# A graph-attention and quantised-FFN kernel: value products with stacked high and low parts, and another order of work on four engines

## The chip, the cores and the metric

The kernel runs on one core of a Trainium2 chip. A core has five engines that run their own instruction queues in order and meet at semaphores: TensorE (PE, matmuls), VectorE (DVE), ScalarE (ACT), GpSimd (POOL) and SyncE (SP, which here only issues DMAs). The metric is the device time of one execution in microseconds (us); smaller is better.

## What is computed

The input has 384 rows (nodes) of 1024 features. In short:

```
y  = layernorm(x)
q  = y @ wq.T + bq ;  k = y @ wk.T + bk ;  v = y @ wv.T + bv
q2 = q @ wiq.T + biq ; k2 = k @ wik.T + bik ; v2 = v @ wiv.T + biv     # 16 heads of 64
mask[n, m] = softplus(weight of the edge's type) where there is an edge, the diagonal filled, else -inf
attn = softmax(q2 @ k2.T / 8 + mask) ;  o = attn @ v2
x = x + o @ wo.T + bo
z = fake_quant(layernorm(x))                  # one scale over the whole tensor, 8 bits
h = fake_quant(silu(z @ w_gate.T) * (z @ w_up.T))   # 352 wide, weights quantised by row
x = x + h @ w_down.T
```

The matrix products of the first half need more precision than one pass of TensorE gives. So each operand is split into a high part (rounded to the matmul's type) and a low part (the rest), and a product is three matmuls: high by high, high by low, low by high.

## The kernel before

**Stages.** All tiles have 128 partitions; N = 384 rows are NT = 3 tiles, F = 1024 features are KT = 8 tiles. The weights come as 56 units of 128x1024, in the order V, V2, Q, Q2, K, K2, WO, eight each, through a ring of four buffers (`raw`, RING = 4). ACT makes the high part of a unit (`w_hi`, `high_part`, L806), POOL or DVE the low part (`w_lo`, `low_part`, L411 and L1005); POOL takes the units 0 to 7 (POOL_FIRST = 8), 42 to 51 and 55, DVE the others. The high part of unit u waits until TensorE is done with unit u-4.

**Front.** The rows are normalised, TensorE turns them in six blocks (L526), ACT copies each block to `xT_hi` (L830), DVE takes the rest as `xT_lo` (L1050). The first V unit waits for both. `project_unit` then runs 24 matmuls of 384 columns in each unit; ACT and DVE take its result with the bias (`yT_hi` L858, `yT_lo` L1069). Beside it DVE looks for edges that are overridden by a later one (`find_doubles`), and TensorE turns the answer for `alive`.

**Edges.** From there POOL scatters the 6144 edges to four arrays in HBM (`layers`), in 48 indirect DMAs (L455), and loads the four arrays back (L463). DVE merges them in the K stage (`classes`, L1191 to L1199), picks the four types (L1107), and POOL adds them into `mask` (L471). DVE's queue in the K stage holds, unit by unit, the low part of the weights of two units ahead, `yT_lo`, and a piece of this.

**Attention** runs in 16 slots, one per head s. TensorE's order in a slot: half a unit of K2 (12 matmuls, up to slot 10) or blocks of the output projection (`first_rows`, from slot 11), `turn_probs(s)` (9 transposes, waits for `pT_lo` of head s-1), `scores(s+2)` (6 matmuls, waits for the masked maxima of head s+1), `values(s-1)` (9 matmuls, into one PSUM bank, waits for `output_tail(s-2)`). ACT: `k2_head` in even slots (L864, two halves), `probs_head(s)` (pT_hi, L929), `exponentials(s+2)` (L871, three), `high_part` in the slots 1, 3, 5, 7 and 8 to 11 (`split_in_slot`), `output_head(s-1)` (L934). DVE: `k2_tail` (L1141), `masked_max(s+2)` (L1092, three), `probs_tail(s)` (pT_lo, L1214), `inverse_sums(s+2)`, `output_tail(s-1)` (L1220). POOL normalises the probabilities (L481). The pages and the trace print q2, o_hi and o_lo as `q`, k2_hi as `k_hi`, v2 as `v`.

**End.** After the output projection the second layer norm, a maximum over everything (DVE; `top_as_row` and `spread_top` carry it over the partitions by TensorE), gate and up projections in bf16, a second such maximum, the down projection and the store. `keep_warm` runs matmuls whose result nobody reads. `spread_scales` turns the row scales of the down weights with 16 fp32 matmuls (L721).

Order is written out by hand in each engine's program.

Of the kernel before, what the change touches and what calls it, by code (L numbers as in the profile page):

```python
# [5 lines left out]
P = 128  # L6
# [9 lines left out]
RING = 4  # L16
# [16 lines left out]
POOL_FIRST = 8  # L33
# [5 lines left out]
def gnn_ffn(nc, x, weights, bias_cols, bo, edge_cols, edge_rows, type_weights, clips, w_gate_up, w_down, layers, out):  # L39
# [14 lines left out]
    with ExitStack() as ctx:  # L54
# [87 lines left out]
        v2_hi = sb("v2_hi", [P, NT, F], F32R)  # L142
        v2_lo = sb("v2_lo", [P, NT, F], F32R)
# [29 lines left out]
        layers_landed = sem("layers_landed")  # L173
# [72 lines left out]
        ROW_GROUPS = (slice(0, 2 * P), slice(2 * P, 3 * P))  # L246
# [20 lines left out]
        def turns_to(j):  # L267

            return sum(2 if kind == "gate_up" else 4 for kind, _ in FFN_JOBS[:j + 1])

# [103 lines left out]
        def _(pool):  # L374
# [40 lines left out]
            for u in range(3):  # L415
                low_part(u)
# [10 lines left out]

            for u in range(3, POOL_FIRST):
                low_part(u)

            pool.wait_ge(norm_ready, NT - 1)
            pool.wait_ge(bo_landed, 16)
            for m in range(NT):
                pool.tensor_tensor(rows[:, m, :], rows[:, m, :], bo_all[:], ALU.add).then_inc(residual_ready, 1)
# [26 lines left out]
            for g in range(LAYERS):  # L461
                pool.wait_ge(written[g], 16 * (EC // LAYERS))
                pool.dma_start(layer_rows[g][:].bitcast(I32),  # L463
                               layers[g][0:N * N, :].rearrange("(m p n) o -> p m (n o)", p=P, n=N)) \
                    .then_inc(layers_landed, 16)
# [12 lines left out]
            def normalise(h):  # L478
                for m in range(NT):
                    pool.wait_ge(inv_ready, NT * h + m + 1)  # L480
# [29 lines left out]
        def _(pe):  # L510
# [5 lines left out]

            pe.wait_ge(ident_ready, 1)
            for n in range(2 * NT):
                m, c = n // 2, n % 2
                if m < NT - 1:  # L520
# [8 lines left out]
            def project_unit(p, i):  # L529
# [8 lines left out]
                for k in range(KT):  # L538
                    if p == V and i == 0 and k % 4 == 0:
                        pe.wait_ge(xT_ready, 2 * NT if k else 2 * NT - 1)  # L540
                    if p == Q2 and i == 0 and k > KT - RING:
# [3 lines left out]
                               k == 0, k == KT - 1)  # L545
                mm.then_inc(unit_done, 1)
# [50 lines left out]
            for i in range(KT):  # L597
                project_unit(V, i)
# [23 lines left out]
            def values(h):  # L622

                first = h // 2 * 2 * D
                width = D * (1 + h % 2)
# [3 lines left out]
                for c in range(NT):  # L629
                    mm = three(bank[VALUES_BANK][0:width, 0:N], v2_hi[:, c, first:first + width],  # L630
                               v2_lo[:, c, first:first + width], pT_hi[h % 2][:, c, :], pT_lo[h % 2][:, c, :],
                               c == 0, c == NT - 1)
# [128 lines left out]
            for q, n in enumerate(TURN_ORDER):  # L761
                c, m = n // NT, n % NT
                pe.wait_ge(xq_ready, q + 1)
                for t in range(IT):
                    if q == 0:
                        pe.wait_ge(x_rounded, ACT_PIECES.index(1) + 1 if t == IT - 1 else 1)
                    if q == 0 and t == 1:
                        pe.wait_ge(third_rounded, 1)
                    if n == 2:
                        pe.wait_ge(gates_used, t + 1)  # L770
                    mm = gate_up(0, t, range(4 * c, 4 * c + 4), slice(m * P, (m + 1) * P))
                    if n in (4, 5):
                        mm.then_inc(gates_done, 1)
                if n == 4:
                    for t in range(IT):
                        if t != 1:
                            pe.wait_ge(x_rounded, len(ACT_PIECES) - (t == 0))
                        gate_up(1, t, range(KT), ROW_GROUPS[0]).then_inc(ups_done, 1)
            for t in range(IT):
                pe.wait_ge(ups_used, t + 1)  # L780
                gate_up(1, t, range(KT), ROW_GROUPS[1]).then_inc(ups_done, 1)
            pe.wait_ge(spread_ready, 2)
            keep_warm(8, SPREAD_BANKS[1])
            top_as_row(1)
            spread_top(1)
            keep_warm(8, SPREAD_BANKS[1])
# [12 lines left out]
        def _(act):  # L799
# [89 lines left out]
            for i in range(KT):  # L889
                h = i // RING  # L890
                high_part(unit(V2, i) + AHEAD)
                if i % RING == RING - 1:
                    for m in range(NT):
# [4 lines left out]
                        act.activation(v2_hi[:, m, h * HALF:(h + 1) * HALF], bank[V2_BANKS[h][m]], ACT.Copy) \  # L898
# [38 lines left out]
            for s in range(HEADS):  # L937
                if k2_of_slot(s) is not None:
                    k2_head(k2_of_slot(s))
                probs_head(s)  # L940
                if s + 2 < HEADS:
# [3 lines left out]
                if s:  # L945
                    output_head(s - 1)
# [21 lines left out]
            def sigmoids(g):  # L968
                for t in range(IT):
                    act.wait_ge(gates_done, IT * g + t + 1)  # L970
                    act.activation(gate_s[:, t, ROW_GROUPS[g]], bank[GATE_UP_BANKS[0][t]][:, ROW_GROUPS[g]], ACT.Sigmoid,
                                   scale=act_scale[:, 0, t:t + 1]).then_inc(gate_sigmoid, 1)

            sigmoids(0)
            for b in range(2):
                act.wait_ge(spread_done, b + 1)
                act.activation(spread[:, b * HALF:(b + 1) * HALF], bank[SPREAD_BANKS[b]], ACT.Copy).then_inc(spread_ready, 1)
            sigmoids(1)
# [463 lines left out]
```

## Time and profile before

| | |
|---|---|
| Time, median of 3 runs | 342.85 us (342.31, 342.85, 346.12) |
| The profiled execution, its own time | 347.19 us |
| its span, first to last instruction | 345.2 us |
| mean granted TensorE clock in it | 0.991 of 2.4 GHz |
| TensorE busy | 321.4 us |
| DVE, ACT, POOL busy | 256.3, 174.2, 181.8 us |

Matmuls are pipelined: the printed duration of one (0.34 us) is about twice the distance to the next. What counts is the distance between starts. The times in rows are us from the span's start.

### The profile page before, as it was taken

To read this page: it belongs to the slowest core of one execution; us is meant where nothing else is said; L and a number is where in the kernel's file an instruction comes from. 1 tells how busy PE (TensorE), PEld (TensorE's weight loads), DVE (VectorE), ACT (ScalarE), POOL (GpSimd) and SP (SyncE) were. 2 spreads that over 40 slices of the span, in tenths; PEclk is the share of its full clock that TensorE was granted. 3 is DMA by queue.
4 is the path that set the end of the run, shared out by engine and by line. 5 is a ranking of instruction groups with operands and counts; after the bars stand their busy time and mean duration, and the time that the engine had idled before them with its cause. 6 is when DMAs were issued, how large, how long until landed. Compare 5 with 4: busy or idle time off the path is not lost.

```text
span 345.2 us, 5249 instructions
## 1 busy us (share of the span) xinstructions
PE 321.4 (93%) x1884; PEld 297.4 (86%) x1885; DVE 256.3 (74%) x475; ACT 174.2 (50%) x288; POOL 181.8 (53%) x179
## 2 busy tenths in 40 slices
PE   0798999999999999999699999999999999999982
PEld 0698998888999999999699998999999878889761
DVE  4899999768477767961999376877687764668686
ACT  2932653242433355553133687779789862513610
POOL 6499794767677767600078634464467850110004
PEclk9999999999999999999899999999999999999998
DMA  7767737584928585797243461430335300000004
GB/s 301 255 227 245 236 132 229 120 319 87 302 101 180 208 217 159 160 234 291 82 136 120 143 183 28 106 90 23 103 108 167 94 30 0 3 0 2 0 2 182
DMA packets 28312, 48.37 MB, mean 140 GB/s; under 512 B 13712, under 2 KB 18688, under 8 KB 28288
## 3 DMA queue, kind: packets, MB, share of 16 engines
q1 hardware_dynamic: 23984, 40.92, 37.9%
q10 hardware_dynamic: 2096, 4.72, 4.4%
q0 software_dynamic: 2208, 2.42, 3.2%
q8 instruction: 15, 0.25, 0.3%
q14 instruction: 9, 0.07, 0.1%
HBM read 38.58 MB, written 3.96 MB: 123 GB/s over the span
## 4 chain that ended last, share of the span: by engine, by line
PE 46%; DMA 16%; POOL 12%; DVE 12%; issue 9%; ACT 4%; POOLq 0%; DVEq 0%; ACTq 0%
PE psum L513 11%; PE psum L514 11%; PE psum L515 11%; DMA layer<-staged 11%; POOL layer L455 7%; PE psum L618 5%; DMA picked<-layer 4%; POOL w_lo L411 2%; DVE w_lo L1005 2%; PE psum L593 2%; PE psum L594 2%; PE psum L757 2%; DVE ffn_out L1380 1%; DVE pT_lo L1214 1%; ACT probs L871 1%
## 5 line engine op out<-in xcount | busy, mean ns | idle before, releaser
L513 PE MATMUL psum<-xT_hi,w_hi 128*128 128x384 f32 x192 | 65.4, 341 | 4.9 <-DVE w_lo L1005 2.9
L806 ACT ACTIVATE w_hi<-raw 128x1024 fp32r<-128x1024 f32 x56 | 58.5, 1053 | 21.5 <-PE psum L515 15.8
L455 POOL DMA_INDIRECT layer<-staged x48 | 55.4, 1155 | 24.4 <-issue 9.7
L514 PE MATMUL psum<-xT_lo,w_hi 128*128 128x384 f32 x192 | 65.2, 340 | 0.0
L515 PE MATMUL psum<-xT_hi,w_lo 128*128 128x384 f32 x192 | 65.2, 339 | 0.0
L411 POOL TENSOR_TENSOR w_lo<-raw,w_hi 128x1024 fp32r<-128x1024 f32 x19 | 48.7, 2574 | 25.7 <-ACT w_hi L806 21.6
L1005 DVE TENSOR_TENSOR w_lo<-raw,w_hi 128x1024 fp32r<-128x1024 f32 x37 | 49.5, 1345 | 7.6 <-ACT w_hi L806 7.3
L481 POOL TENSOR_SCALAR probs<-probs,row_inv 128x384 f32<-128x384 f32 x48 | 27.5, 590 | 38.0 <-DVE row_inv L1101 38.0
L858 ACT ACTIVATE yT_hi<-psum,bias 128x384 fp32r<-128x384 f32 x24 | 14.0, 583 | 60.4 <-PE psum L515 60.4
L513 PE MATMUL psum<-yT_hi,w_hi 128*128 128x384 f32 x128 | 43.1, 337 | 0.0
L515 PE MATMUL psum<-yT_hi,w_lo 128*128 128x384 f32 x128 | 43.0, 336 | 0.0
L514 PE MATMUL psum<-yT_lo,w_hi 128*128 128x384 f32 x128 | 43.0, 336 | 0.0
L513 PEld LDWEIGHTS psum<-xT_hi,w_hi 128*128 128x128 f32 x192 | 36.6, 191 | 5.8 <-DVE w_lo L1005 3.2
L515 PEld LDWEIGHTS psum<-xT_hi,w_lo 128*128 128x128 f32 x192 | 36.7, 191 | 0.0
L514 PEld LDWEIGHTS psum<-xT_lo,w_hi 128*128 128x128 f32 x192 | 36.5, 190 | 0.0
L871 ACT ACTIVATE probs<-probs,neg_max 128x384 f32<-128x384 f32 x48 | 29.0, 607 | 2.6 <-DVE neg_max L1092 2.2
L1092 DVE CUSTOM_DVE_ANT_0 probs<-psum,mask 128x384 f32<-128x384 f32 x48 | 24.2, 554 | 6.8 <-PE psum L594 6.4
L471 POOL TENSOR_TENSOR mask<-mask,picked 128x1152 f32<-128x1152 f32 x4 | 14.4, 3599 | 26.2 <-DVE picked L1107 26.2
L513 PEld LDWEIGHTS psum<-yT_hi,w_hi 128*128 128x128 f32 x128 | 24.1, 188 | 0.4
L514 PEld LDWEIGHTS psum<-yT_lo,w_hi 128*128 128x128 f32 x128 | 24.1, 188 | 0.0
L515 PEld LDWEIGHTS psum<-yT_hi,w_lo 128*128 128x128 f32 x128 | 24.1, 188 | 0.0
L1214 DVE TENSOR_TENSOR pT_lo<-psum,pT_hi 128x1152 fp32r<-128x1152 f32 x16 | 21.6, 1353 | 3.2 <-ACT pT_hi L929 3.2
(167 smaller groups left out, 679.1 us busy)
## 6 DMA issues: line engine op xcount, KB each, us to landing
raw<-weights SPq DMA_DIRECT2D x56, 512.0 KB, 4.3
ffn_raw<-w_gate_up ACTq DMA_DIRECT2D x6, 512.0 KB
layer<-picked SPq DMA_DIRECT2D x3, 576.0 KB, 7.1
rows<-x_rows SPq DMA_DIRECT2D x3, 512.0 KB, 4.1
k_hi<-k_hi SPq DMA_DIRECT2D x16, 96.0 KB, 2.8
k_lo<-k_lo SPq DMA_DIRECT2D x16, 96.0 KB, 2.5
ffn_raw<-w_down ACTq DMA_DIRECT2D x4, 352.0 KB
out_rows<-rows SPq DMA_DIRECT2D x5, 256.0 KB, 2.0
```

What stands on the lines that cost most here:

```text
L411: pool.tensor_tensor(w_lo[:, r, :], raw[r][:], w_hi[:, r, :].bitcast(F32), ALU.subtract) \
L455: pool.indirect_dma_start(layers[g], bass.IndirectOffsetOnAxis(ap=staged[b][:, 0, g:g + 1], axis=0), staged[b][:, 1, g:g + 1], None).then_ ...
L481: pool.tensor_scalar(probs[h % 2][:, m, :], probs[h % 2][:, m, :], row_inv[:, h % 2, m:m + 1], 1.0, ALU.mult, ALU.mult).then_inc(probs_rea ...
L513: pe.matmul(out_ap, a_hi, b_hi, start=first, stop=False)
L514: pe.matmul(out_ap, a_hi, b_lo, start=False, stop=False)
L515: return pe.matmul(out_ap, a_lo, b_hi, start=False, stop=last)
L618: mm = pe.transpose(bank[3 + c][:, m * P:(m + 1) * P], probs[h % 2][:, m, c * P:(c + 1) * P], ident[:])
L806: act.activation(w_hi[:, r, :], raw[r][:], ACT.Copy).then_inc(hi_split, 1)
L871: act.activation(probs[b][:, m, :], probs[b][:, m, :], ACT.Exp, bias=neg_max[:, b, m:m + 1], scale=-1.0, accum_out=row_sum[:, b, m:m + 1]) ...
L1005: dve.tensor_tensor(w_lo[:, r, :], raw[r][:], f32(w_hi[:, r, :]), ALU.subtract).then_inc(lo_split, 1)
L1092: dve.tensor_tensor_reduce(out=probs[b][:, m, :], in0=bank[m][:, 0:N], in1=mask[:, m, :], scale=-SCALE, scalar=3.0e38, op0=ALU.add, op1=AL ...
L1214: dve.tensor_tensor(pT_lo[h % 2][:], psum[:, 3:3 + NT, 0:N], f32(pT_hi[h % 2][:]), ALU.subtract) \
```

## The change

**Values.** `v2` now holds, for each pair of heads, four quarters of 64 columns side by side: high of the even head, low of the even head, low of the odd head, high of the odd head. For the heads 0 to 9 (`SIDE_BY_SIDE`), `values` loads high and low of a head as one 128-column operand and runs it over `pT_hi` and `pT_lo`: 2 matmuls for each of three tiles, not 3. One half of the bank then holds what comes from the high part, the other what comes from the low part; DVE adds the other half in a second instruction of `output_tail`. The product of low by low, left out before, is in it now.

**Slots.** DVE runs `probs_tail(s)` ahead of `masked_max(s+2)`, and `output_tail(s-1)` ahead of `inverse_sums(s+2)`, which is now one reciprocal over three tiles. ACT runs `output_head(s-1)` ahead of `exponentials(s+2)`.

**Front.** TensorE runs 26 matmuls without use once the first rows have landed, and 8 more after the first two turned blocks. The first V unit runs as `first_unit`: 8 matmuls that need `w_hi` and `xT_hi` alone, 8 with `w_lo`, 8 with `xT_lo`. POOL makes the low parts of units 0 to 8 before it prepares the edges, and the three additions of `bo` to the rows go from POOL to DVE (V2 units 0, 2, 4).

**Edges.** DVE waits for each of the four arrays by itself: for two in K unit 0, for the others in K unit 1.

**End.** `spread_scales` goes from ahead of the first `top_as_row` to behind the up projections; six `keep_warm` matmuls stand there, not three. The gates are computed over all 384 rows before the ups, so sigmoid, gate and up products come in pieces of 384 columns (the last up in 256 and 128).

The core of the diff:

```diff
-POOL_FIRST = 8
+POOL_FIRST = 9
...
+            def warm_up(count):
+
+                for _ in range(count):
+                    pe.matmul(bank[0][:, 0:2 * P], ident_b[:], ones[:].bitcast(BF16), start=True, stop=True)
...
+            pe.wait_ge(x_landed[0], 16)
+            warm_up(26)
...
+            def first_unit():
+
+                blocks = [slice(k * P, (k + 1) * P) for k in range(KT)]
+                pe.wait_ge(hi_split, 1)
+                for k in range(KT):
+                    if k % 4 == 0:
+                        pe.wait_ge(xT_hi_ready, 2 * NT if k else 2 * NT - 1)
+                    pe.matmul(bank[0][:, 0:N], w_hi[:, 0, blocks[k]], xT_hi[:, k, :], start=k == 0, stop=False)
...
+                    if h in SIDE_BY_SIDE:
+                        both = quarters[:, 2 * e * D:2 * (e + 1) * D]
+                        pe.matmul(bank[VALUES_BANK][:, 0:N], both, pT_hi[e][:, c, :], start=c == 0, stop=False)
+                        mm = pe.matmul(bank[VALUES_BANK][:, 0:N], both, pT_lo[e][:, c, :], start=False, stop=c == NT - 1)
...
                 probs_head(s)
+                if s:
+                    output_head(s - 1)
                 if s + 2 < HEADS:
                     exponentials(s + 2)
                 if split_in_slot(s) is not None:
                     high_part(split_in_slot(s))
-                if s:
-                    output_head(s - 1)
...
+                if i in (0, 2, 4):
+                    if i == 0:
+                        dve.wait_ge(norm_ready, NT - 1)
+                        dve.wait_ge(bo_landed, 16)
+                    dve.tensor_tensor(rows[:, i // 2, :], rows[:, i // 2, :], bo_all[:], ALU.add).then_inc(residual_ready, 1)
...
-                    dve.wait_ge(layers_landed, 16 * LAYERS)
-                    dve.tensor_tensor(picked[0][:], picked[0][:], picked[1][:], ALU.max)
+                    dve.wait_ge(layers_landed[0], 16)
+                    dve.wait_ge(layers_landed[1], 16)
...
+                if h in SIDE_BY_SIDE:
+                    step(ins)
+                    ins = dve.tensor_tensor(o_lo[a, h // 2, :], bank[VALUES_BANK][other, 0:N], rest, ALU.add)
...
+                probs_tail(s)
                 if s + 2 < HEADS:
                     masked_max(s + 2)
-                probs_tail(s)
+                if s:
+                    output_tail(s - 1)
                 if s + 2 < HEADS:
                     inverse_sums(s + 2)
-                if s:
-                    output_tail(s - 1)
...
             pe.wait_ge(ffn_turned, 16 * turns_to(len(FFN_JOBS) - 1))
             for n in TURN_ORDER:
                 c, m = n // NT, n % NT
                 if n == 2:
-                    pe.wait_ge(diagonals_ready, KT)
-                    spread_scales(0)
-                    pe.wait_ge(var_ready, 2 * NT)
-                    spread_scales(1)
-                    keep_warm(3, TOP_ROW_BANKS[0])
+                    keep_warm(6, TOP_ROW_BANKS[0])
...
+            pe.wait_ge(diagonals_ready, KT)
+            spread_scales(0)
+            spread_scales(1)
+            pe.wait_ge(gates_used, 2)
+            keep_warm(2, GATE_UP_BANKS[0][1])
             top_as_row(1)
             spread_top(1)
-            keep_warm(8, SPREAD_BANKS[1])
+            keep_warm(9, GATE_UP_BANKS[0][1])
```

What ACT's queue holds in an odd slot and the even slot behind it, before (slots 3 and 4; q_0 is o_hi):

```order
L929 ACTIVATE pT_hi<-psum 128x1152 [waits probs_turned]
L871 ACTIVATE probs,row_sum<-probs,neg_max 128x384 [waits scored] x3
L806 ACTIVATE w_hi<-raw 128x1024 [waits unit_done,w_landed1]
L934 ACTIVATE q_0<-psum,bias 64x384 [waits values_done]
L864 ACTIVATE k_hi<-psum,bias 64x384 [waits unit_done]
L864 ACTIVATE k_hi<-psum,bias 64x384
L929 ACTIVATE pT_hi<-psum 128x1152 [waits probs_turned]
L871 ACTIVATE probs,row_sum<-probs,neg_max 128x384 [waits scored] x3
```

The same slots of the changed kernel:

```order
L962 ACTIVATE pT_hi<-psum 128x1152 [waits probs_turned]
L967 ACTIVATE q_0<-psum,bias 64x384 [waits values_done]
L904 ACTIVATE probs,row_sum<-probs,neg_max 128x384 [waits scored] x3
L839 ACTIVATE w_hi<-raw 128x1024 [waits unit_done,w_landed1]
L897 ACTIVATE k_hi<-psum,bias 64x384 [waits unit_done]
L897 ACTIVATE k_hi<-psum,bias 64x384
L962 ACTIVATE pT_hi<-psum 128x1152 [waits probs_turned]
L967 ACTIVATE q_0<-psum,bias 64x384 [waits values_done]
```

Between a slot's pT_hi and its exponentials now stands the high part of the output before.

DVE's queue in an odd slot, before (q_1 is o_lo):

```order
L1092 ISA probs,neg_max<-psum,mask 128x384 [waits probs_turned,scores_done]
L1092 ISA neg_max 128x1
L1092 ISA probs,neg_max<-psum,mask 128x384 [waits probs_turned,scores_done]
L1092 ISA neg_max 128x1
L1092 ISA probs,neg_max<-psum,mask 128x384 [waits probs_turned,scores_done]
L1092 ISA neg_max 128x1
L1214 TENSOR_TENSOR pT_lo<-psum,pT_hi 128x1152 [waits pT_hi_ready]
L1101 RECIPROCAL row_inv<-row_sum 128x1 [waits exp_ready] x3
L1220 SCALAR_TENSOR_TENSOR q_1<-psum,bias,q_0 64x384 [waits o_hi_ready]
```

and of the changed kernel:

```order
L1253 TENSOR_TENSOR pT_lo<-psum,pT_hi 128x1152 [waits pT_hi_ready]
L1125 ISA probs,neg_max<-psum,mask 128x384 [waits probs_turned,scores_done]
L1125 ISA neg_max 128x1
L1125 ISA probs,neg_max<-psum,mask 128x384 [waits probs_turned,scores_done]
L1125 ISA neg_max 128x1
L1125 ISA probs,neg_max<-psum,mask 128x384 [waits probs_turned,scores_done]
L1125 ISA neg_max 128x1
L1260 SCALAR_TENSOR_TENSOR picked<-psum,bias,q_0 64x384 [waits o_hi_ready]
L1265 TENSOR_TENSOR q_1<-psum,picked 64x384 [waits dve_step]
L1132 RECIPROCAL row_inv<-row_sum 128x3 [waits exp_ready]
```

pT_lo has moved from behind the three masked maxima to ahead of them. In the K stage, DVE's queue around K unit 1 is now as follows; the merges with the third and fourth array stand behind the low part of the weights (the row that waits for hi_split) of K unit 3, ahead of which it waited for all four before:

```order
L1102 SCALAR_TENSOR_TENSOR yT_lo<-psum,bias,yT_hi 128x384 [waits y_hi_ready]
L1231 TENSOR_TENSOR classes<-classes,picked 128x1152 [waits layer_landed2]
L1233 TENSOR_TENSOR classes<-classes,picked 128x1152 [waits layer_landed3,dve_step]
L1038 TENSOR_TENSOR w_lo<-raw,w_hi 128x1024 [waits hi_split,dve_step]
```

## Rows read from the trace of the kernel before

**Rows 1.** The page, part 1: busy us, share of the span, instructions.

```profile
PE 321.4 (93%) x1884; PEld 297.4 (86%) x1885; DVE 256.3 (74%) x475; ACT 174.2 (50%) x288; POOL 181.8 (53%) x179
```

**Rows 2.** Timeline of TensorE in the front: start, us, engine, line, operation, tiles [idle before].

```profile
9.66 1.94 PE L526 MATMUL psum<-ident,normed 128*128 128x128 f32 x8 [9.66 <-ACT normed L816]
...
16.35 0.41 PE L513 MATMUL psum<-xT_hi,w_hi 128*128 128x384 f32 x1 [1.01 <-DVE xT_lo L1050]
```

**Rows 3.** Timeline of ACT in the front.

```profile
14.88 1.09 ACT L830 ACTIVATE xT_hi<-psum 128x512 fp32r<-128x512 f32 x2 [0.26 <-PE psum L526]
```

**Rows 4.** Waits of TensorE: engine and line waited for, us in total, times, longest.

```profile
PE psum L513 <- POOL w_lo L411: 1.1, 1, 1.1
```

**Rows 5.** Timelines of DVE and POOL at the end of the V stage.

```profile
48.41 2.18 DVE L1005 TENSOR_TENSOR w_lo<-raw,w_hi 128x1024 fp32r<-128x1024 f32 x1
...
54.39 1.21 DVE L1005 TENSOR_TENSOR w_lo<-raw,w_hi 128x1024 fp32r<-128x1024 f32 x1
...
43.76 9.09 POOL L434 TENSOR_TENSOR rows<-rows,bo_all 128x1024 f32<-128x1024 f32 x3
```

**Rows 6.** Timelines of DVE, TensorE and ACT in the K stage.

```profile
163.20 1.36 DVE L1191 TENSOR_TENSOR picked<-picked 128x1152 f32<-128x1152 f32 x1 [5.97 <-DMA picked<-layer]
...
167.14 0.44 PE L513 MATMUL psum<-xT_hi,w_hi 128*128 128x384 f32 x1 [2.86 <-DVE w_lo L1005]
...
164.32 0.58 ACT L858 ACTIVATE yT_hi<-psum,bias 128x384 fp32r<-128x384 f32 x1 [1.76 <-PE psum L515]
...
173.17 0.59 ACT L858 ACTIVATE yT_hi<-psum,bias 128x384 fp32r<-128x384 f32 x1 [7.32 <-PE psum L515]
```

**Rows 7.** A stretch of it: busy us by engine (instructions), granted clock, DMA.

```profile
169.00:170.00 1.00, 1.00 (x4) 1.00 (x4) 0.96 (x2) 0.00 (x0) 0.00 (x0) 0.50 0.78 307
```

**Rows 8.** Timeline of TensorE in slot 3 and the start of slot 4.

```profile
220.63 1.14 PE L618 MATMUL psum<-ident,probs 128*128 128x128 f32 x9
...
222.65 0.33 PE L513 MATMUL psum<-pT_hi,v_hi 128*64 128x384 f32 x1
...
224.20 0.34 PE L513 MATMUL psum<-yT_hi,w_hi 128*128 128x384 f32 x1
...
226.29 1.14 PE L618 MATMUL psum<-ident,probs 128*128 128x128 f32 x9
```

**Rows 9.** Timeline of ACT in the attention slots 0, 10 and 14.

```profile
205.71 1.14 ACT L929 ACTIVATE pT_hi<-psum 128x1152 fp32r<-128x1152 f32 x1
206.95 0.62 ACT L871 ACTIVATE probs<-probs,neg_max 128x384 f32<-128x384 f32 x1
...
260.46 1.18 ACT L864 ACTIVATE k_hi<-psum,bias 64x384 fp32r<-64x384 f32 x2 [0.19 <-PE psum L515]
...
262.98 0.62 ACT L871 ACTIVATE probs<-probs,neg_max 128x384 f32<-128x384 f32 x1 [0.17 <-DVE neg_max L1092]
...
264.79 1.04 ACT L806 ACTIVATE w_hi<-raw 128x1024 fp32r<-128x1024 f32 x1
...
280.11 1.14 ACT L929 ACTIVATE pT_hi<-psum 128x1152 fp32r<-128x1152 f32 x1 [0.89 <-PE psum L618]
```

**Rows 10.** Timeline of DVE in slots 0 and 14.

```profile
206.34 0.56 DVE L1092 CUSTOM_DVE_ANT_0 probs<-psum,mask 128x384 f32<-128x384 f32 x1
...
281.28 1.36 DVE L1214 TENSOR_TENSOR pT_lo<-psum,pT_hi 128x1152 fp32r<-128x1152 f32 x1 [1.42 <-ACT pT_hi L929]
```

**Rows 11.** The chain that ended last, in order of time: start, us on it, what.

```profile
207.87 1.28 DVE pT_lo L1214
```

**Rows 12.** Groups by line: tiles, shapes, count | busy us, mean ns | idle before.

```profile
L1220 DVE SCALAR_TENSOR_TENSOR q<-psum,bias,q 64x384 fp32r<-64x384 f32 x16 | 9.9, 616 | 13.5 <-ACT q L934 13.4
```

**Rows 13.** Timelines of TensorE and DVE around the first maximum of the end.

```profile
317.86 1.95 PE L721 MATMUL psum<-diagonals,ones 128*128 128x128 f32 x16
...
320.13 0.27 PE L728 MATMUL psum<-ident,top 128*1 128x128 f32 x1
...
318.90 0.17 DVE L1287 TENSOR_REDUCE top<-extremes 128x1 f32<-128x14 f32 x1
```

More of the change, by code:

```diff
@@ L172, in gnn_ffn @@
         written = [sem(f"written{g}") for g in range(LAYERS)]
-        layers_landed = sem("layers_landed")
+        layers_landed = [sem(f"layer_landed{g}") for g in range(LAYERS)]
         picked_ready = sem("picked_ready")
@@ L414, in _ @@
             pool.wait_ge(norm_last_ready, 1)
-            for u in range(3):
+            for u in range(POOL_FIRST):
                 low_part(u)
@@ L595, in scores @@
                         .then_inc(scores_done, 1)
-            for i in range(KT):
+            first_unit()
+            for i in range(1, KT):
                 project_unit(V, i)
@@ L622, in values @@
             def values(h):
-                first = h // 2 * 2 * D
-                width = D * (1 + h % 2)
+                e, pair = h % 2, h // 2
                 if h:
@@ L759, in gate_up, with gate_piece @@
                 return mm
-            for q, n in enumerate(TURN_ORDER):
-                c, m = n // NT, n % NT
+            def gate_piece(t, q):
+                c, m = TURN_ORDER[q] // NT, TURN_ORDER[q] % NT
                 pe.wait_ge(xq_ready, q + 1)
-                for t in range(IT):
[L765 to L778, printed above, removed]
@@ new lines, in _ @@
+            for q in range(GATES_BY_PIECE):
+                for t in range(IT):
+                    gate_piece(t, q)
+            for t in range(IT):
+                for q in range(GATES_BY_PIECE, 2 * NT):
+                    mm = gate_piece(t, q)
+                mm.then_inc(gates_done, 1)
+            for t, b, group in UPS:
+                if b == GATE_UP_BANKS[0][0]:
+                    pe.wait_ge(gates_used, 1)
+                for k in range(KT):
+                    mm = pe.matmul(bank[b][:, group], gate_upT[:, k, 1, t * P:(t + 1) * P], xqT[:, k, group],
+                                   start=(k == 0), stop=(k == KT - 1))
+                mm.then_inc(ups_done, 1)
@@ L1352, in _ @@
             gates(0)
-            for t in range(IT):
-                ups(0, t)
-            largest(10, 0, slice(0, IT))
             gates(1)
-            ups(1, 0)
-            ups(1, 1)
-            largest(10 + IT, 1, slice(0, IT - 1))
-            ups(1, IT - 1)
-            step(largest(10 + 2 * IT - 1, 1, slice(IT - 1, IT)))
-            dve.tensor_reduce(top[:, 1:2], top[:, 10:10 + 2 * IT], AX.X, ALU.max).then_inc(top_ready, 1)
+            ups(0)
+            gates(2)
+            largest(0)
@@ L1363, in _ @@
+            ups(1)
+            largest(1)
+            ups(2)
+            largest(2)
+            ups(3)
+            step(largest(3))
+            dve.tensor_reduce(top[:, 1:2], top[:, 10:10 + len(UPS)], AX.X, ALU.max).then_inc(top_ready, 1)
             top_of_row(1)
```

124 lines of the change are left out of this document (68 added, 56 removed).

## The prediction

> **What bounds the kernel now.** I read the page's busy shares first: TensorE is busy 93% of the span [rows 1], so time is won where its work shrinks or its waits go, and lost where it is made to wait. Next its waits: in the front it waits for the turned input (1.01 us) [rows 2] and for a low part of weights from POOL (1.1) [rows 4], and in the K stage 2.86 us for a low part from DVE, which itself stood 5.97 us waiting for the edge arrays [rows 6]. That third wait costs more than it says. ACT's copies of the units K2 and K3 of that stage start 8.85 us apart (164.32 and 173.17) [rows 6]; a unit is 24 matmuls of 0.172 us, from nine matmuls in 1.55 us [rows 8], so 4.1 us. The wait costs 4.7 us: 3.0 of standing still and 1.7 because the granted clock is at 0.50, its 1.2 GHz level, in the stretch behind it [rows 7]. In attention a slot of TensorE lasts 5.66 us (220.63 to 226.29) without a gap [rows 8]; it is the bound there, with ACT close behind.
>
> **The change, part by part.** The sum is made against the profiled execution, 347.19 us.
>
> *Values.* Ten heads lose three matmuls each: 30 x 0.172 = 5.2 us of TensorE, slots 1 to 10 shrink from 5.66 to 5.14. This is a gain only where TensorE stays the bound. DVE gets ten more instructions of at most 0.62 us [rows 12], behind the masked maxima, where DVE has room. Nothing is taken for them: the next values product needs them some 2.7 us after pT_lo, and TensorE's wait for that (under 1 us) is smaller than the one that comes next. If that cover were gone they would cost up to 10 x 0.7 = 7 us; this end is kept.
>
> *The slots' new order.* This is the term that decides. Before, ACT made pT_hi(s), went straight on to exponentials(s+2), and DVE had done their masked maxima meanwhile: the row of slot 10 shows a wait of 0.17 us only [rows 9]. Now DVE makes pT_lo(s) first, which waits for pT_hi(s), and the maxima of s+2 stand behind it. ACT's exponentials wait for them, and pT_hi(s+1) stands behind the exponentials in ACT's queue. So a ring closes over both engines, once a slot:
> - pT_hi to pT_lo: 280.11 to 281.28, 1.17 us [rows 9, 10];
> - pT_lo to the first maximum: 1.28 [rows 11];
> - first maximum to first exponential: 206.34 to 206.95, 0.61 [rows 9, 10];
> - three exponentials: 262.98 to 264.79, 1.81 [rows 9].
>
> Together 4.87 us. ACT's other work is in the ring too: the high part of weights, 1.04, in eight slots, and k2_head, 1.18, in the slots 2, 4, 6, 8 and 10 [rows 9]. Only output_head fits into ACT's gap. From pT_hi(0) to pT_hi(14) that is 14 x 4.87 + 8 x 1.04 + 5 x 1.18 = 82.4 us. Before, it is 280.11 - 205.71 = 74.4 [rows 9]. **Plus 8.0 us**, and the 5.2 us that TensorE no longer needs turn into waiting: the ring takes 5.9 us a slot, TensorE 5.14. Hand-over delays may add 0.1 a slot (+1.4); a ring whose links overlap by 0.1 gives back as much. TensorE's half units of K2 wait for k2_tail as well, but then end about when pT_lo does.
>
> *Front.* Eight transposes take 1.94 us, 0.24 each [rows 2]; in attention nine take 1.14 [rows 8]. So TensorE starts slow, and the 26 useless matmuls, in time that it spends waiting, make the transposes about twice as fast. ACT's copies then follow one another at 0.54 [rows 3] without the waits of about 0.25 before them: some 0.9 us. The first unit starts after five copies instead of after the last xT_lo: 0.9 more. Its successor needs POOL's low part, which follows ACT; I take 1.6 of the 1.8. The 1.1 of [rows 4] goes too, since POOL no longer prepares edges between two low parts. **Minus 2.8** (bounds 1.1 and 3.2). The additions of bo cost DVE 3 x 1.21 in V2 beside TensorE's work. One stands ahead of `alive`, which starts the scatter; but a low part ahead of it has moved to POOL, and DVE's low part at 48.41 took 2.18 us while POOL made these additions, against 1.21 at 54.39 without them [rows 5]. So I let the scatter start 3 us earlier, in step with TensorE. The Trainium skill ("SBUF — State Buffer", the section on ports) says that a GpSimd instruction and a DVE instruction with two SBUF inputs exclude each other; by that rule, with which the rows agree, the move is no loss.
>
> *K stage.* DVE makes the low part of K3 before it waits for the third and fourth array. The fourth lands at 163.2 [rows 6]; two merges of 1.36 and a low part of 1.21 later K4 has its weights, at about 165.8, and TensorE wants them at 164.15 + 4.15 = 168.3. The wait goes, with its slow clock: **minus 4.7**. What is late next are the low parts of K6 and K7, by my count with about 1 us in hand; the lower bound is a gain of 3.
>
> *End.* The maximum is there at 318.90 + 0.17 = 319.07, TensorE turns it at 320.13, after the scales and three matmuls [rows 13]: minus 1.0. The scales come back ahead of the second maximum, 1.8 us, where DVE's work on the ups covers all but some 0.3: **minus 0.7** (0 to 1.2).
>
> Sum: 347.2 + 8.0 - 2.8 - 4.7 - 0.7 = **347.0 us** for an execution like the profiled one: no change against it.
>
> **Against the median.** The runs are 342.31, 342.85 and 346.12, and the profile 347.19: two pairs some 4 us apart. The K wait of 4.7 us hangs on when scattered DMAs land, and is the one piece that can come and go by that much; everything else that the sum touches is compute. I take it that the two runs near 342.5 don't have it, or only a little. Then they have nothing to win there, and the changed kernel lands at 347 in all runs: 342.85 + 8.0 - 2.8 - 0.7 = 347.35 without the K term, 347.0 by the other way. I predict 346.8. A measurement of this kernel can tell about 1% from no change, 3.4 us.
>
> **Rivals.**
> - *Forecast* (chance 0.60): the ring, 346.8, own range 344.5 to 349.5.
> - *The offset is the profile's own* (0.17): the two runs near 342.5 have the K wait too, and lose it. The same sum on the median gives 342.85 - 0.2 = 342.7. For it: one number cannot say which; against it: the run of 346.12.
> - *TensorE stays the bound* (0.12): the ring doesn't close, as the maxima slip in during pT_hi or the links overlap. Then values give their 5.2 us: 347.2 - 5.2 - 2.8 - 4.7 - 0.7 = 333.8, up to 338 if ACT's 4.75 us a slot get in the way. It decides where the ring falls under 5.14 us a slot, from 5.9. For it: before, the two engines kept up. Against it: the queues are in order, and the printed order leaves no way around.
> - *The clock falls in attention* (0.11): TensorE now has gaps of about 1 us in each slot. Behind the gap of 2.86 us the clock fell, and it cost 1.7 us [rows 6, 7]; after the 1.01 us of the front it did not [rows 2]. If it fell in every second slot, seven times 1.7 less the 0.7 a slot that it would have waited anyway: 347 + 5 = 352. The Trainium skill ("TensorE: Matmul & The Clock Gate", "A second HAM failure mode") tells of a kernel whose short gaps between groups of matmuls made the clock swing; by it this would happen. The trace has no such case.
>
> **How the numbers follow.** Slower by over 1% is above 346.3: just over half of the forecast (0.37 of 0.60) and the clock (0.11): 0.48. Faster by over 1%, below 339.4: the third rival, 0.11. Within 1%: 0.41. The range takes in the second rival and most of the forecast, 342.3 to 350; it leaves out 0.12 below and some 0.08 above.
>
> **What would show it.** pT_hi to pT_hi about 4.9 us in an even slot and 7.1 in an odd one of the first eight (5.66 both before); ACT's exponentials waiting for DVE's maxima, and these for pT_hi; TensorE with some 8 to 10 us of waits for pT_lo, o_lo and k_lo. The first V unit at 14.5, `alive` near 52.5, no wait and no 0.50 clock in the K stage, the first maximum turned when it is made. I am wrong if slots last 5.2 us or less, or if waits of TensorE turn up in K or V2.

## The result, and the profile after

The changed kernel takes 352.7 us (median of 349.66 to 352.82), the kernel before 344.5 beside it: a ratio of 1.0239, interval 1.0137 to 1.0341. That it is slower is clear of noise, that it is so by over 2% is not. 346.8 was forecast. The profiled execution took 352.65 us, its span is 350.9 us, its mean granted clock 0.983 of 2.4 GHz. Busy times, as in [rows 1]:

```profile
PE 323.9 (92%) x1871; PEld 297.9 (85%) x1871; DVE 259.9 (74%) x451; ACT 173.4 (49%) x285; POOL 174.1 (50%) x177
```

TensorE has 13 instructions fewer and is busy 2.5 us longer: some of its matmuls ran slowly.

**Ahead of attention the times are as forecast.** TensorE's timeline in the front, beside [rows 2]:

```profile
9.45 1.09 PE L537 MATMUL psum<-ident,normed 128*128 128x128 f32 x8 [0.53 <-ACT normed L849]
...
14.41 1.63 PE L564 MATMUL psum<-xT_hi,w_hi 128*128 128x384 f32 x8 [0.54 <-ACT xT_hi L863]
```

The eight transposes take 1.09 us, not 1.94; the first unit starts at 14.41 (forecast 14.5). `alive` is there at 52.0 (forecast near 52.5, before 55.5). The K stage has no wait and the clock at 1.00. But POOL's last load of an edge array also starts some 10 us sooner than before (138.35 is the start of two, the second at about 139.1), and DVE merges the arrays without a wait (from the timelines of POOL and DVE):

```profile
138.35 1.50 POOL L465 DMA_DIRECT2D picked<-layer  x2
...
158.08 1.35 DVE L1231 TENSOR_TENSOR classes<-classes,picked 128x1152 f32<-128x1152 f32 x1
159.46 1.36 DVE L1233 TENSOR_TENSOR classes<-classes,picked 128x1152 f32<-128x1152 f32 x1
```

In the kernel before the last load was this one, and DVE had to wait for it:

```profile
148.96 0.75 POOL L463 DMA_DIRECT2D picked<-layer  x1 [3.67 <-DMA layer<-staged]
```

The first copy of turned probabilities, `pT_hi`(0), starts at 197.79, and did at 205.71 [rows 9]: 7.9 us earlier, where front and K stage together were put at 7.5.

**Attention is not.** ACT's timeline, the copies `pT_hi` of the heads 0 to 4 and 14, and an exponential between them:

```profile
197.79 1.14 ACT L962 ACTIVATE pT_hi<-psum 128x1152 fp32r<-128x1152 f32 x1
...
202.64 1.11 ACT L962 ACTIVATE pT_hi<-psum 128x1152 fp32r<-128x1152 f32 x1
...
205.65 0.62 ACT L904 ACTIVATE probs<-probs,neg_max 128x384 f32<-128x384 f32 x1 [1.05 <-DVE neg_max L1125]
...
209.59 1.13 ACT L962 ACTIVATE pT_hi<-psum 128x1152 fp32r<-128x1152 f32 x1
...
216.88 1.14 ACT L962 ACTIVATE pT_hi<-psum 128x1152 fp32r<-128x1152 f32 x1 [2.36 <-PE psum L644]
...
223.87 1.13 ACT L962 ACTIVATE pT_hi<-psum 128x1152 fp32r<-128x1152 f32 x1
...
286.60 1.11 ACT L962 ACTIVATE pT_hi<-psum 128x1152 fp32r<-128x1152 f32 x1
```

From head 0 to head 14 that is 88.8 us; before it was 74.4 [rows 9], and 82.4 was forecast. The ring is there: 4.85 us from head 0 to 1, 6.95 to head 2 (forecast 4.9 and 7.1), and exponentials that wait for the maxima. But from head 2 to 3 it takes 7.29 us, not 4.87, and there ACT waits 2.36 us for TensorE. TensorE's waits say for whom:

```profile
PE psum L515 <- POOL w_lo L421: 9.2, 4, 2.8
...
PE psum L644 <- DVE pT_lo L1253: 2.9, 5, 1.3
```

Four times the half unit of K2 at L515 waits for a low part of weights from POOL, in the slots 3, 5, 7 and 9. The chain that ended last shows how that low part came to be late (start, us, what):

```profile
206.09 0.47 DVE probs L1125
206.56 0.01 DVE neg_max L1125
206.56 0.54 DVE picked L1260
207.10 0.02 issue
207.12 0.56 DVE q L1265
207.68 0.10 DVE row_inv L1132
207.78 0.08 issue
207.86 1.71 POOL probs L483 x3
209.57 2.32 POOL w_lo L421
211.89 0.04 issue
211.94 0.45 PE psum L515
```

The masked maxima, the two instructions of the output's tail and the inverse of the row sums come one after the other on DVE; POOL normalises three tiles, and only then makes the low part. (The last exponential, which the inverse needs as well, ends at about the same time as the tail.) `rest` of the tail is printed as `picked`, `o_lo` as `q`. Behind three of the four waits TensorE runs at half speed. Windows around the four waits (columns: window, us, busy time and instructions of PE, PEld, DVE, ACT, POOL, granted clock, DMA share, GB/s):

```profile
211.00:218.00 7.00, 6.06 (x29) 5.97 (x30) 3.89 (x10) 3.35 (x8) 2.59 (x4) 0.76 0.47 131
225.00:232.00 7.00, 5.79 (x27) 5.75 (x28) 4.14 (x10) 3.32 (x9) 2.86 (x4) 0.76 0.49 133
239.00:246.00 7.00, 5.50 (x35) 5.46 (x36) 5.10 (x11) 3.92 (x10) 3.15 (x4) 1.00 0.44 131
253.00:260.00 7.00, 6.81 (x33) 6.72 (x34) 3.86 (x11) 3.98 (x8) 3.79 (x5) 0.76 0.48 131
```

In three of them the clock went down to 0.50, the 1.2 GHz level, for about 3 us. Where it did, the next `pT_hi` came 7.29, 7.29 and 7.27 us behind the last; in the window from 239, with a wait as long (2.13 us) and the clock up, 5.72 us. From head 14 to the span's end it is 64.3 us, before 65.1: 0.8 less, 0.7 was forecast.

### The profile page after: what moved, and what is told of

It is laid out like the page before. It is cut to its first block, busy times and chain, and to the rows that moved or that the text cites. A ratio compares the mean times of both kernels' runs of the same rounds, so it can differ in the third digit from the quotient of the medians.

```text
span 350.9 us, 5200 instructions
## 1 busy us (share of the span) xinstructions
PE 323.9 (92%) x1871; PEld 297.9 (85%) x1871; DVE 259.9 (74%) x451; ACT 173.4 (49%) x285; POOL 174.1 (50%) x177
## 4 chain that ended last, share of the span: by engine, by line
PE 72%; ACT 9%; DVE 8%; POOL 5%; issue 4%; DMA 1%; DVEq 0%
PE psum L515 22%; PE psum L517 21%; PE psum L516 21%; ACT pT_hi L962 3%; ACT probs L904 3%; POOL w_lo L421 3%; DVE probs L1125 2%; POOL probs L483 2%; PE psum L644 2%; PE psum L785 1%; PE psum L809 1%; ACT w_hi L839 1%; DVE ffn_out L1427 1%; DMA rows<-x_rows 1%; ACT xT_hi L863 1%
## 5 line engine op out<-in xcount | busy, mean ns | idle before, releaser
L517 PE MATMUL psum<-xT_hi,w_lo 128*128 128x384 f32 x184 | 61.8, 336 | 0.0
L516 PE MATMUL psum<-xT_lo,w_hi 128*128 128x384 f32 x184 | 61.8, 336 | 0.0
L515 PE MATMUL psum<-xT_hi,w_hi 128*128 128x384 f32 x184 | 61.8, 336 | 0.0
L515 PE MATMUL psum<-yT_hi,w_hi 128*128 128x384 f32 x128 | 45.5, 355 | 9.2 <-POOL w_lo L421 9.2
L1038 DVE TENSOR_TENSOR w_lo<-raw,w_hi 128x1024 fp32r<-128x1024 f32 x36 | 45.9, 1277 | 7.0 <-ACT w_hi L839 6.8
L517 PE MATMUL psum<-yT_hi,w_lo 128*128 128x384 f32 x128 | 44.9, 351 | 0.0
L516 PE MATMUL psum<-yT_lo,w_hi 128*128 128x384 f32 x128 | 44.9, 350 | 0.0
L516 PEld LDWEIGHTS psum<-xT_lo,w_hi 128*128 128x128 f32 x184 | 34.6, 188 | 0.0
L515 PEld LDWEIGHTS psum<-xT_hi,w_hi 128*128 128x128 f32 x184 | 34.6, 188 | 0.0
L517 PEld LDWEIGHTS psum<-xT_hi,w_lo 128*128 128x128 f32 x184 | 34.6, 188 | 0.0
L515 PEld LDWEIGHTS psum<-yT_hi,w_hi 128*128 128x128 f32 x128 | 25.3, 198 | 10.6 <-POOL w_lo L421 10.4
```

The lines of the kernel that those rows point to most:

```text
L515: pe.matmul(out_ap, a_hi, b_hi, start=first, stop=False)
L516: pe.matmul(out_ap, a_hi, b_lo, start=False, stop=False)
L517: return pe.matmul(out_ap, a_lo, b_hi, start=False, stop=last)
L1038: dve.tensor_tensor(w_lo[:, r, :], raw[r][:], f32(w_hi[:, r, :]), ALU.subtract).then_inc(lo_split, 1)
```

## The experiments

The theory going in: the forecast's ring is real and costs 8 us; the other 6.4 us of attention are the four waits for POOL and the clock behind them. "Attention" below is always the time from `pT_hi`(0) to `pT_hi`(14). Ratios are to the kernel before on the same chip.

**Both old orders.** On ACT and DVE the order of a slot is the old one, all else is changed.

```diff
 ACT  probs_head(s)
+     exponentials(s + 2), high_part(...)
      output_head(s - 1)
-     exponentials(s + 2), high_part(...)
 DVE
+     masked_max(s + 2)
      probs_tail(s)
-     masked_max(s + 2)
-     output_tail(s - 1)
      inverse_sums(s + 2)
+     output_tail(s - 1)
```

> The changed kernel with the old order of a slot put back on ScalarE and VectorE (head's high part behind the exponentials, masked maxima ahead of the low part of pT, the tail of the output last). Stacking of heads 0 to 9, front and end stay as changed. Theory (the ring of ScalarE, VectorE and POOL through a slot costs the time): attention, from pT_hi(0) to pT_hi(14), falls from 88.8 us to 70 to 74.4 us, TensorE has no wait for POOL's low parts of K2, the time is 352.7 - 14.4 to 352.7 - 19 = 334 to 338 us. Rival (the second instruction of the output's tail, or the side-by-side layout, costs it): attention stays over 80 us, the time stays over 344 us.

Measured 339.11 us, ratio 0.9863 (0.9771 to 0.9955), attention 75.2 us. The order of the slots costs all 13.6 us. But both figures lie about 1 us above what was expected (338 and 74.4 us at most), and TensorE still waits for POOL's low parts, four times: attention did not get below its 74.4 us of before, with 30 matmuls fewer in it. Its chain of waits has POOL in it again:

```profile
216.64 0.15 DVE row_inv L1132
...
216.88 1.72 POOL probs L483 x3
218.59 2.38 POOL w_lo L421
...
221.01 0.45 PE psum L515
```

TensorE waits only 0.27 us there, but the chain closes every second slot and sets 5.57 us a slot, where TensorE's own work is 5.17.

**The new order alone**, in the kernel before: the same edit the other way round.

> The kernel before with nothing but the new order of a slot on ScalarE and VectorE. No side-by-side values, old front and end, inverse sums in three instructions. Theory (the order alone makes the ring): attention 82 to 88 us in place of 74.4, the time 8 to 14 us over the kernel before, so a ratio of 1.02 to 1.04. Rival (the order is harmless without the longer tail of the output and the single wait for all three row sums): attention 74 to 77 us, ratio under 1.01.

Measured 352.17 us, ratio 1.023 (1.0099 to 1.036), attention 82.6 us:

```profile
204.31 1.14 ACT L929 ACTIVATE pT_hi<-psum 128x1152 fp32r<-128x1152 f32 x1
...
286.91 1.11 ACT L929 ACTIVATE pT_hi<-psum 128x1152 fp32r<-128x1152 f32 x1
```

The ring by itself, forecast at 82.4. TensorE's waits for POOL's low part are 1.22 and three times about 0.5 us here, and no window of attention has a lower clock. (TensorE's instructions have other lines in this kernel; L929 is the L962 of the changed one.)

**K2's weights split a slot earlier**, in the changed kernel.

```diff
-return unit(K2, 4) + s // 2 if s % 2 else None
+return unit(K2, 4) + s // 2 if s % 2 == 0 else None
```

> The changed kernel with the splits of K2's weights 4 to 7 given one slot earlier (slots 0, 2, 4, 6 in place of 1, 3, 5, 7), so that POOL makes each low part a slot ahead of TensorE's need. Everything else as changed, the new order too. Theory (the 6.4 us by which attention came out longer than forecast are four waits of TensorE for these low parts, 9.2 us, and the clock at half behind three of them): those waits go, no window of attention has a clock under 0.9, attention 82 to 83 us, the time 346 to 347 us. Rival A (the clock falls by the ring's own gaps): the waits go and the clock still falls; 350 to 352 us. Rival B (the split only moves the delay to POOL's normalising of the slot it now stands in): 351 to 353 us.

Measured 345.93 us (1.0074, 1.0036 to 1.0111), attention 82.0 us:

```profile
197.81 1.13 ACT L962 ACTIVATE pT_hi<-psum 128x1152 fp32r<-128x1152 f32 x1
...
279.82 1.11 ACT L962 ACTIVATE pT_hi<-psum 128x1152 fp32r<-128x1152 f32 x1
```

With one table changed the waits for POOL and the slow clock are gone, and what is left is the forecast. Both rivals fall: the ring's own gaps do not pull the clock down.

**Useless matmuls in the waits.**

```diff
 def k2_unit(c, half):  # half 0
+    if c >= 4:
+        for _ in range(12):
+            pe.matmul(bank[7][:, 0:N], yT_hi[:, 0, 0:P], yT_lo[:, 0, :], start=True, stop=True)
     pe.wait_ge(lo_split, u + 1)
```

> The changed kernel with 12 useless matmuls of 384 columns (some 2.07 us) on TensorE in front of each of its four waits for POOL's low part of K2 4 to 7, into a bank that the unit clears afterwards; they fill the waits and lengthen nothing where these are 2.1 us or longer. Theory (behind these waits the clock halves and the 12 matmuls of the half unit cost about 1.5 us more, three times): no window of attention has the clock under 0.9, attention 84.3 to 85.8 in place of 88.8 us, 348 to 350 us. Rival (the slow clock lies in TensorE's spare time): 352 us and more.

Measured 349.92 us (1.0218, 1.02 to 1.0236), attention 86.0 us, TensorE's first such wait, and the window of the first slow stretch:

```profile
210.47 2.38 PE L599 MATMUL psum<-yT_lo,yT_hi 128*128 128x384 f32 x12 [1.19 <-DVE k_lo L1175]
212.68 0.34 PE L515 MATMUL psum<-yT_hi,w_hi 128*128 128x384 f32 x1
```

```profile
211.00:218.00 7.00, 7.00 (x45) 6.97 (x44) 4.93 (x11) 3.52 (x8) 2.79 (x4) 1.00 0.46 131
```

So the slow clock by itself was worth at least 2.8 of the 88.8 us: the useless matmuls start late, since they too wait for `k_lo` (1.19 us), and the half unit starts 0.6 us after the low part is there. The remaining 4.0 us to 82.0 are the waits, with that overrun. The distances of `pT_hi` say more closely what the clock cost. With it down they were 7.29, 7.29 and 7.27 us; with it up, behind a wait of the same kind, 5.72 for the first two (the window from 239) and 5.92 for the third (the same place in the version without stacking, next). That is 4.5 us for the clock, and 2.3 of the 6.8 for the waits. One of the changed kernel's four runs fits this: it took 349.66 us at a mean clock of 0.993, the others 352.7 at 0.983. That it had two falls fewer is an estimate, since it has no profile.

**No head side by side**, new order.

```diff
-SIDE_BY_SIDE = range(10)
+SIDE_BY_SIDE = range(0)
```

> The changed kernel with no head's values side by side: each value product has three matmuls again and the output's tail one instruction. The new order, front and end stay. Theory (the ring sets the slot, TensorE is not the bound, and VectorE's second tail instruction adds about 0.5 us to the delay of the inverse sums in 9 slots): the ten more matmuls' 5.2 us of TensorE lie in its waits; attention 84 to 89 us, the time 347 to 353 us. Rival (the side-by-side form with its second instruction is the cause): attention back to about 76 us, the time about 340 us.

Measured 348.39 us (1.0132, 1.0038 to 1.0226); the profiled run took 349.99, with attention at 86.1 us. Both are inside the range, but leaving the stacking out wins 4.3 us, which the theory had given no mechanism for. TensorE's waits for POOL shrink from 2.1 to 1.16 us in three of the four slots, and the clock falls behind the first only, of 1.80 us:

```profile
PE psum L515 <- POOL w_lo L421: 5.3, 4, 1.8
```

The second tail instruction is not the cause. First the changed kernel, then the one without stacking, at the first of the waits:

```profile
209.53 2.35 POOL L421 TENSOR_TENSOR w_lo<-raw,w_hi 128x1024 fp32r<-128x1024 f32 x1
211.94 0.45 PE L515 MATMUL psum<-yT_hi,w_hi 128*128 128x384 f32 x1 [2.81 <-POOL w_lo L421]
```

```profile
209.56 2.37 POOL L421 TENSOR_TENSOR w_lo<-raw,w_hi 128x1024 fp32r<-128x1024 f32 x1
211.98 0.45 PE L515 MATMUL psum<-yT_hi,w_hi 128*128 128x384 f32 x1 [1.80 <-POOL w_lo L421]
```

The low part is ready at the same time, 2.3 us behind the `pT_hi` before it, and so it is at the other three; the inverse sums wait for the last exponential in any case. TensorE only comes to it later, since its values products are longer. And where the clock is up the two kernels take the same from `pT_hi` to `pT_hi` there, 5.72 and 5.75 us. So what the stacking cost with the new order is the clock: three falls in place of one in the two profiles (88.8 against 86.1 us), and, as the unprofiled runs without stacking took 1.5 to 1.8 us less than the profiled one, by estimate three in place of none in the medians.

With the order alone the last three waits were about 0.5 us, and there the low part is ready 1.7 us behind `pT_hi`, 0.6 sooner. Its trace shows POOL start on the first tile while the last inverse is still to be made; with the single reciprocal over three tiles it starts when all are. That was read from the traces, and not run by itself.

**One engine's order at a time.** First VectorE's old order with ScalarE's new one, then the reverse.

> The changed kernel with only VectorE's old order put back (masked maxima ahead of pT's low part, output tail last); ScalarE keeps the new one (output's high part ahead of the exponentials). Theory (VectorE's order closes the ring): exponentials no longer wait for maxima behind pT_lo; but ScalarE now waits for the values product before them, 2.2 us behind the transposes, then 0.6 of its own, 1.9 of exponentials, with 1.04 and 1.18 of weights and K2 in their slots: about 14 x 4.7 + 8 x 1.04 + 5 x 1.18 = 80 us of attention, some 344 us. Rival (only the two orders together cost time): attention 75 to 76 us as with both old, 339 to 340 us.

Measured 344.47 us (1.0061, 1.0043 to 1.0079), attention 80.1 us, the figures worked out, but in part by luck. TensorE waits 6.7 us for POOL's low parts, which the working left out: two slots together take 12.25 us up to head 9, where it had 11.6, and later slots take less. ScalarE's new order is no help either: it costs 4.9 us of attention against both old orders.

> The changed kernel with only ScalarE's old order put back (exponentials ahead of the output's high part); VectorE keeps the new one (pT_lo, masked maxima, output tail, inverse sums). Theory (the ring closes over VectorE's order): exponentials still wait 1.2 to 1.3 us a slot for the maxima behind pT_lo; and now the output's high part comes after them, so VectorE's tail and inverse sums wait for it, POOL's low parts are later still: attention 88 to 95 us, 352 to 358 us. Rival (ScalarE's order is what costs): attention 75 to 78 us, 339 to 342 us.

Measured 370.96 us (1.0823, 1.0785 to 1.086), attention 106.2 us. The direction is right, the size is missed by 11 us at least. TensorE's waits in attention:

```profile
210.27 0.44 PE L658 MATMUL psum<-pT_hi,v 128*128 128x384 f32 x1 [2.17 <-DVE q L1265]
214.48 0.69 PE L515 MATMUL psum<-yT_hi,w_hi 128*128 128x384 f32 x1 [2.88 <-POOL w_lo L421]
228.15 0.45 PE L658 MATMUL psum<-pT_hi,v 128*128 128x384 f32 x1 [1.45 <-DVE q L1265]
232.36 0.69 PE L515 MATMUL psum<-yT_hi,w_hi 128*128 128x384 f32 x1 [2.88 <-POOL w_lo L421]
```

Now everything is in one line: maxima, exponentials, weights, the output's high part, two tail instructions, inverse sums, POOL, the half unit at half clock, and back. It closes every second slot, in 17.9 us the first time and 17.2 to 17.5 after that. The two halves of the new order belong together: DVE's order is bad with either of ScalarE's, and worse with the old one.

**Both old orders, K2's weights a slot earlier.**

> The kernel with both old orders (339.1 us) and with the splits of K2's weights 4 to 7 one slot earlier. In its slots 1 to 9 every pT_hi follows the last after 5.56 us and TensorE needs 5.17; the chain there runs over POOL's low part, which TensorE waited 0.27 us for. Theory: POOL was its bound; slots 1 to 9 fall to 5.2, attention from 75.2 to about 71.6 us, 335.5 us in all. Rival (ScalarE or VectorE bound it at 5.56 anyway): no change, 339 us.

Measured 337.46 us (0.9856, 0.9838 to 0.9873), attention 73.6 us. Of the 3.6 us expected in attention 1.6 came. What is late next stands in its chain:

```profile
221.94 0.95 ACT w_hi L839
...
222.91 0.58 ACT q L967
...
223.52 0.64 DVE picked L1260
...
224.18 0.56 DVE q L1265
...
224.79 0.44 PE psum L658
```

The high part of weights stands ahead of the output's high part on ACT, and both tail instructions and the values product wait behind it.

**The same two without stacking.** First with the splits where they were, then early.

> The changed kernel with both old orders and no head side by side: what is left of the change are its front, K stage and end, and the single inverse of three row sums. Theory 1 (front, K stage and end are worth against the kernel before's median only about 4 us, since its undisturbed runs lack most of the K wait; and the stacking's 5.2 us of TensorE bought about nothing in the 339.1 us version, whose slots of 5.56 us were bound by POOL's chain where TensorE without stacking needs 5.69): attention 75 to 76.5 us, 339 to 341 us. Rival (the stacking gives its 5.2 us): 344 us.

> The 337.5 us version (both old orders, K2's weights split one slot earlier) with no head side by side. Theory (without POOL's chain TensorE is the bound without stacking, 5.69 us a slot in slots 1 to 9 against 5.44 measured with it): attention 75.5 to 76.5 in place of 73.6 us, 339.5 to 340.5 us, so stacking is worth 2 to 3 of its 5.2 us. Rival (VectorE's second tail instruction and its wait take all of it back): 337.5 us or less.

Measured 338.23 us (0.9848, 0.9773 to 0.9922) and 338.47 us (0.9853, 0.9778 to 0.9928), attention 74.4 and 74.4 us. Both times are about 1 us under what I expected, because attention went to TensorE's bound exactly: from 204 to 254 us it is busy without a gap in both. With the old orders the stacking costs 0.9 us as the kernel stands (339.11 against 338.23), and wins 1.0 us with the splits early, not 2 to 3.

**High part of weights last on ACT.** The 337.5 us version with one step moved.

```diff
 ACT  exponentials(s + 2)
-     high_part(...)
      output_head(s - 1)
+     high_part(...)
```

> The 337.5 us version with one more step moved on ScalarE: the high part of weights behind the output's high part, so that its 1.04 us no longer stands ahead of o_hi, which VectorE's two tail instructions and then the values product wait for (TensorE waited 0.7 us for these in three slots, and its slots come in pairs of 10.88 us where its own work is 10.34). Theory: pairs of slots fall to 10.4, attention from 73.6 to about 71.6 us, 335.5 us. Rival (ScalarE is itself full at 10.9 a pair, or masked maxima set the pace): 337.5 us.

Measured 333.38 us, ratio 0.9707 (0.9634 to 0.978): faster than both kernels, 19.3 us under the changed one. Attention is 69.4 us, 2 us less than expected, since more than the pairs of slots gained: these fell from 10.88 to 10.29, and from head 9 to head 12 it takes 14.7 us, 17.2 before this edit. TensorE has no gap from slot 3 to 6:

```profile
213.50:234.50 21.00, 21.00 (x136) 20.87 (x136) 19.04 (x45) 18.87 (x39) 12.01 (x16) 1.00 0.32 88
```

Here the stacking gives its full price: 74.4 - 69.4 = 5.0 us of attention against the versions without it. (The high part last was not run without stacking; there TensorE had no gap to win from slot 2 to slot 9.)

**Without the useless matmuls of the front.** The 333.4 us version less the 34 warm-ups.

> The 333.4 us version without the 34 useless matmuls ahead of the turning of the input. The prediction's term for the front, minus 2.8 us, had 0.9 of it from them. Theory: eight transposes take 1.94 us again in place of 1.09, ScalarE's copies wait for them, the first unit starts 0.9 us later and everything after it too: 334.3 us. Rival (the first units wait for something else, the split weights for instance, so that the delay is caught up): 333.4 us.

Measured 334.95 us (0.9759, 0.967 to 0.9847), single runs 334.37 to 336.46.

```profile
9.49 1.94 PE L534 MATMUL psum<-ident,normed 128*128 128x128 f32 x8 [9.49 <-ACT normed L846]
...
15.36 1.63 PE L561 MATMUL psum<-xT_hi,w_hi 128*128 128x384 f32 x8 [0.34 <-ACT xT_hi L860]
```

Transposes of 1.94 us are back. The first unit starts at 15.36, with the warm-ups at 14.65; since the input was ready 0.2 us earlier here, they are worth 0.9 us. At `pT_hi`(0) 0.5 us is left of it (198.63 against 198.14), 0.7 with the 0.2. The time moved by 1.6, but its runs spread over 2 us.

## Why the prediction was wrong

- **Front, K stage, end: right in size against the profile.** 7.9 us for 7.5 and 0.8 for 0.7. The front gave 1.9 us up to the first unit and the wait of 1.05 for POOL, 3.0 in all; the terms given for it add up to 2.7, where 2.8 is written. The version with these three alone (no stacking, old orders) has a span of 336.8 us against 345.2, 8.4 us less, where the terms sum to 8.2. The warm-ups' share was measured at 0.9 us at the first unit, as taken, and 0.5 to 0.7 at the start of attention.
- **K stage: the wait went, but not by the step that was given.** The prediction let the fourth array land at 163.2 as before, and counted on DVE making the low part of K3 ahead of it. (Its 165.8 for K4's weights takes one merge, not the two it names; with two it is 167.1, still ahead of 168.3. And TensorE stood still for 2.86 us, not 3.0.) In the changed kernel the last load was issued at about 139.1 and took at most 10.9 us, so all arrays were there by about 150. In the old order DVE asks for them at about 157, and so would not have waited either. The scatter's earlier start, 3.5 us, gives a part of the 10 us; the rest is not explained. The split wait did its work only in the version without warm-ups, where the last array came at about 161 and TensorE still had no wait. The right size has luck in it.
- **Against the median: mostly right.** Over all its runs the kernel before gave 24 times 341.7 to 343.0 us and 15 times 344.9 to 349.7; of the versions with the new K stage all spread over 0.1 to 0.6 us, except the one with the front undone and the three in which the clock falls behind a wait for POOL. The profile of before is of the upper group. So the K stage is worth nearly nothing against the usual run: 338.23 against 342.88 is 4.7 us less, and front and end were put at 3.5, which leaves about 1 for it. That the lower group lacks the K wait is not shown, as no such run was profiled.
- **The slots' ring: right in mechanism and size.** 82.4 forecast; 82.6 with the order alone, 82.0 in the changed kernel with the K2 weights early. With its four waits gone the changed kernel takes 345.93 us, 0.9 under the forecast.
- **The step that failed** is "TensorE's half units of K2 wait for k2_tail as well, but then end about when pT_lo does", and with it the ring's term of 8.0 us, in which POOL has no part. The half units wait for POOL's low part of the weights too. POOL's queue has the normalising of head s+2 in front of it, and that waits for the inverse sums, which the ring makes late: they need the last exponential. The low part is ready 2.3 us behind `pT_hi`, TensorE waits 2.1 to 2.8 us for it in four slots, and behind three of the waits the clock falls. I followed the moved steps on DVE, ACT and TensorE, and not one queue further. It cost 88.8 against 82.0, 6.8 us: 4.5 the clock and 2.3 the waits, by the distances of `pT_hi` (at least 2.8 the clock, by the run with useless matmuls in the waits).
- **"Nothing is taken for them"**, on DVE's second tail instructions, held for this path: the low part is ready at the same time with and without them. That the upper bound of 7 us given there is near the 6.8 is chance.
- **The rival "the clock falls in attention"** named 352 us, and 352.7 was measured, so its number was hit, but its cause was another: not gaps of the ring of about 1 us, which leave the clock alone in the versions of 82.0 and 82.6 us, but waits of 2.1 and 2.8 us for POOL. Of the section of the Trainium skill that stood beside it ("TensorE: Matmul & The Clock Gate", "A second HAM failure mode": short gaps between groups of matmuls make the clock swing) the traces bear out that the clock swings within a few us, and not that any frequent gap does it: in those two versions it stays up.
- **Values: right that it's worth 5.2 us only where TensorE is the bound.** Stacking cost 4.3 us with the new order, by longer waits of TensorE and the clock behind them, 0.9 with the old one, and gave 5.0 once both chains through POOL and ACT were out of the way.

## What to carry to other kernels

When a step moves on one engine, follow every queue that it feeds to its end, also where the next engine seems half idle: POOL, 50% busy, had the wait that cost 7 us with the clock behind it, because the late thing stood behind another in its queue. Work made ahead of need (weights for a later slot) was the cheapest thing to move here: one table, and 6.8 us. And a saving on the busiest engine shows only after the chains that close at the same length are cut one by one: here the full 5 us came in only with the last of three edits.

## What the runs showed of the hardware

- Whether the granted clock falls behind a wait of TensorE is not settled by its length. In the changed kernel it fell behind waits of 2.81, 2.12 and 2.10 us and stayed up behind one of 2.13, the window 239 to 246 above; without stacking it fell behind one of 1.80. It fell behind all four of 2.88 and 2.89 us with VectorE's new order alone. It stayed up behind four of 1.65 to 1.67 us (VectorE's old order alone), and behind one of 2.16 us in the K stage of the kernel with the order alone.
- A fall to 0.50 for about 3 us cost 1.4 to 1.6 us each time in attention (7.29 and 7.27 us from `pT_hi` to `pT_hi` against 5.72 and 5.92 with the clock up).
- After 9.5 us without work TensorE's first transposes take 0.24 us each and 0.14 after the useless matmuls, while the clock column says 1.00 in both kernels (window 8 to 12 us). The column misses this slow start; the durations show it.
